# A rewritten instruction order on four engines, and one more fp32 down product, in an attention and mixture-of-experts kernel

## The chip, the cores and the metric

The kernel runs on all 8 cores of one Trainium2 chip. Each core works alone, on one half of one of four sequences. The metric is the device time of one execution in microseconds (us), that of the slowest core.

## The reference

`x` is 4 sequences of 1024 rows of 128 numbers, in fp32. A layer of attention with a distance bias and a normalisation come first, then a layer of shared and routed experts and a second normalisation:

```
f = x @ W + b
a = softmax(f @ f.T + 0.01 * clip(|i - j|, 0, 10))
x1 = layernorm(x + a @ f)
g = sigmoid(x1 @ gate_w + gate_b); the 2 largest of 16 are kept, divided by their sum
e_k = (silu(x1 @ wg_k) * (x1 @ wu_k)) @ wd_k        for 16 experts of inner width 64
out = layernorm(x1 + shared(x1) + sum_k g_k * e_k)
```

The shared expert has the same form as a routed one, with no gate.

## The kernel before

Every core owns 512 rows and attends to all 1024 of its sequence. The five engines run programs of their own, written out by hand as lists of calls of small helpers; semaphores order them against each other. So the order of work on each engine is the order of its list: PE's in lines 589 to 677, ScalarE's (ACT) in 777 to 829, VectorE's (DVE) in 1027 to 1097, GpSimd's (POOL) in 324 to 364. The inputs are brought in by DMAs of the SP queue at the start, and the result goes out in two DMAs.

Most products are made from split operands: a number is kept as a rounded high part and the rest, the low part, both of type fp32r, and a product is high times high, low times high and high times low. PE runs an fp32r product in one pass. An fp32 product from unsplit operands takes two passes in the records. A split costs a copy to fp32r (ACT or POOL) and a subtraction (DVE or POOL).

The expert stage works on the transposed x1 (128 x 512, two halves of 256 columns). Two experts are stacked to a pair, which makes 8 pairs of inner width 128. For pairs 0 to 5 each half is a piece of its own, pairs 6 and 7 are one piece of 512 columns each: 14 pieces. `PIECES` gives the banks of PSUM of each. Pieces 0 to 5 are the first halves, 6 to 11 the second ones, 12 and 13 the pairs 6 and 7. For each piece PE makes the gate product (`gate_of`, L475) and the up product (`up_of`, L488), three products each (`three`, L468 to L473); `gate_up` is both. ACT applies silu (`silu`, L726), DVE multiplies by the up product (`gated`, L985). `shared_up` does the same for the shared expert. A bank that is used again is waited for by semaphore: `su_ok` counts the calls of `gated`, `sg_ok` those of `silu`.

The router runs among these pieces. PE makes the logits of each half (`logits`, L457, which needs the transposed x1 of that half: `transpose_x1`, L451). DVE and ACT work out the sigmoid from a silu, find the two largest, add them (`top_sum`, L962), and split the gates (`gates_high` on ACT, `gates_low` on DVE, L979). PE transposes them (`transpose_gates`, L505), ACT copies the result (`keep_gates`, L738), and PE spreads one gate per expert over a pair's rows (`spread_gates`, L513). DVE weighs each pair by them (`weigh`, L992).

The down stage adds everything into two banks, one for each half of 256 columns: twice x1 (`residual`, L530), the shared expert (`shared_down`, L539), and the pairs. For the split pairs `down_high` (L551) makes two products from the high part of the hidden values, `down_low` (L557) one from the low part. ACT makes the high parts (`h_high`, L734), and the low ones come from POOL (L359) or, for the pairs in `DVE_LO`, from DVE (`h_low`, L997). `SPLIT_DN` says how many pairs are split; pair 7 is not, it is multiplied in fp32 by `down_full` (L564). The down weights are centred (`centre_dn`, L307) and split (`split_dn`, L316) on POOL.

The tail takes the sum of squares (ACT `squares`, PE `sum_squares` L569), the variance on DVE (`variance2`), the power -0.5 on POOL (`root` L301 for the first norm, L364 for the second), copies and transposes y (`keep_y`, `transpose_y`), scales it, and sends it out.

Of the kernel before, what the change touches and what calls it, by code (L numbers as in the profile page):

```python
# [33 lines left out]
def build(nc, S, E, I):  # L34
# [6 lines left out]
    NB = S // BANK  # L41
    TB = BANK // P
    SG_SLOTS = 4
    SPLIT_DN = QN - 1
    N_WARM = 10
    ROWS = P // (2 * E)
    assert OWN == BANK and 2 * I == P and 2 * E == 32 and HT == 2 and NB == 2
# [19 lines left out]
    with ExitStack() as ctx:  # L67
# [105 lines left out]
        N_PIECES = len(PIECES)  # L173

        W_WAS = [max([n for n, piece in enumerate(PIECES) if b in (piece[3], piece[5])], default=None) for b in W_BANK]
        DVE_LO = (1, 5, 6)

        def weighed(q):

# [80 lines left out]
        def _(pool):  # L260
# [40 lines left out]
            def root(half):  # L301

                cols = slice(half * HT, (half + 1) * HT)
                pool.wait_ge(eps_ok, half + 1)
                pool.tensor_tensor(rstd[:, cols], var_eps[:, cols], minus_half[:], ALU.pow).then_inc(rstd_ok, 1)

            def centre_dn(n):  # L307

                a, e = C_PARTS[n]
                pool.wait_ge(dn_sum_ok, n + 1)  # L310
                pool.tensor_scalar(dn_mean[:, a:e], dn_mean[:, a:e], 1.0 / P, None, ALU.mult).then_inc(dn_mean_ok, 1)
                pool.wait_ge(dn_mean_ok, n + 1)
                pool.tensor_tensor(dn_c[:, a:e, :], dn_raw[:, a:e, :], dn_mean[:, a:e].unsqueeze(2).broadcast_to([P, e - a, P]),
                                   ALU.subtract).then_inc(dn_c_ok, 1)
# [25 lines left out]
            split_up(7)  # L340
            split_up(8)
            pool.wait_ge(dn_in, 16)
            root(1)
            centre_dn(0)
            centre_dn(1)
            pool.wait_ge(dn_c_ok, len(C_PARTS))
            split_dn(0)
# [19 lines left out]
        def _(pe):  # L367
# [83 lines left out]
            def transpose_x1(half):  # L451
                pe.wait_ge(x1_ok, half + 1)
                for j in range(HT):
                    last = pe.transpose(bank(X1_BANK[half], j * P, (j + 1) * P), x1[:, half * HT + j, :], ident[:])
                last.then_inc(x1T_ps, 1)

            def logits(half):  # L457

                pe.wait_ge(x1T_lo_ok, half + 1)
                pe.wait_ge(const_ok, 2)  # L460
                for t in range(half * HT, (half + 1) * HT):
                    rows = slice(t * P, (t + 1) * P)
                    pe.matmul(bank(Z_BANK, t * 2 * E, (t + 1) * 2 * E), x1T_hi[:, rows], gw[:], start=True, stop=False)
                    last = pe.matmul(bank(Z_BANK, t * 2 * E, t * 2 * E + E), x1T_lo[:, rows], gw[:, 0:E], start=False,
                                     stop=True)
                last.then_inc(z_ps, 1)
# [20 lines left out]

            def up_of(n):  # L488
                q, a, e, _, _, u_bank, u_col, (_, was) = PIECES[n]
                if was is not None:  # L490
                    pe.wait_ge(su_ok, was + 1)
                three(bank(u_bank, u_col, u_col + e - a), up_at(q) + 1, a, e).then_inc(up_ps, 1)

            def gate_up(n):
                gate_of(n)
                up_of(n)

            def shared_up(a, e):
                pe.wait_ge(up_ok, SH_PART + 1)
                pe.wait_ge(x1_ok, 1)  # L500
                last = three(bank(M_BANK, a, e), U_SHARED, a, e)
                if e == OWN:
                    last.then_inc(sh_ps, 1)
# [47 lines left out]
            def down_high(q, half):  # L551
                pe.wait_ge(dn_lo_ok, dn_part(q))
                pe.wait_ge(h_hi_ok, q + 1)
                pe.matmul(bank(D_BANK[half], 0, HALF), dn_hi[:, q, :], h_hi[:, q, half_of(half)], start=False, stop=False)  # L554
                pe.matmul(bank(D_BANK[half], 0, HALF), dn_lo[:, q, :], h_hi[:, q, half_of(half)], start=False, stop=False)  # L555

            def down_low(q, half):  # L557
                wait_h_lo(q)
                last = pe.matmul(bank(D_BANK[half], 0, HALF), dn_hi[:, q, :], h_lo[:, q, half_of(half)], start=False,  # L559
                                 stop=q == SPLIT_DN - 1)  # L560
                if q == SPLIT_DN - 1:
                    last.then_inc(d_ps, 1)

            def down_full(q, half):  # L564
                pe.wait_ge(dn_c_ok, len(C_PARTS))
                pe.wait_ge(h_ok, q + 1)
                pe.matmul(bank(D_BANK[half], 0, HALF), dn_c[:, q, :], h[:, q, half_of(half)], start=False, stop=False)
# [46 lines left out]
            gate_up(0)  # L614
            gate_up(1)
            gate_up(2)
            gate_up(3)
            logits(0)
            transpose_x1(1)
            shared_up(0, HALF)  # L620
            gate_up(4)
            logits(1)
            gate_up(5)
            gate_up(6)
            gate_up(7)
            shared_up(HALF, OWN)
            gate_up(8)
            gate_up(9)
            gate_up(10)
# [9 lines left out]
            residual(0)  # L639
            shared_down(0)  # L640
            down_high(0, 0)
            down_high(1, 0)
            residual(1)
            shared_down(1)
            down_high(0, 1)
            down_high(1, 1)
            spread_gates(4)
            spread_gates(5)
            spread_gates(6)
            spread_gates(7)  # L650
            down_low(0, 0)
            down_low(0, 1)
            down_high(2, 0)
            down_high(2, 1)
            down_low(1, 0)
            down_low(1, 1)
            down_high(3, 0)
            down_high(3, 1)
            down_low(2, 0)
            down_low(2, 1)  # L660
            down_high(4, 0)
# [2 lines left out]
            down_low(3, 1)  # L664
            down_high(5, 0)
            down_high(5, 1)
            down_high(6, 0)
            down_high(6, 1)
            for half in range(2):
                down_low(4, half)  # L670
                down_low(5, half)
                down_full(7, half)
                down_low(6, half)
            sum_squares(0)
            sum_squares(1)
            transpose_y(0)
# [3 lines left out]
        def _(act):  # L680
# [40 lines left out]
            def silu_logits():  # L721
                act.wait_ge(safe_ok, 1)
                act.activation(silu_z[:].rearrange("p t e -> p (t e)"), safe_z[:].rearrange("p t e -> p (t e)"),
                               ACT.Silu).then_inc(silu_z_ok, 1)

            def silu(n):  # L726
                q, a, e, g_bank, g_col, *_ = PIECES[n]
                act.wait_ge(gate_ps, n + 1)
                act.wait_ge(up_ps, n + 1)
                if n >= SG_SLOTS:  # L730
                    act.wait_ge(su_ok, n - SG_SLOTS + 1)
                act.activation(sg[:, n % SG_SLOTS, 0:e - a], bank(g_bank, g_col, g_col + e - a), ACT.Silu).then_inc(sg_ok, 1)  # L732
# [5 lines left out]
            def keep_gates():  # L738
                act.wait_ge(gT_ps, 1)
                act.activation(gT[:], bank(Z_BANK), ACT.Copy).then_inc(gT_ok, 1)  # L740
# [61 lines left out]
            x1_high(1)  # L802
            silu(3)
            silu(4)
            silu(5)
            silu_logits()
            silu(6)
            silu(7)
            silu_shared()
            silu(8)  # L810
            silu(9)
            silu(10)
            gates_high()
            silu(11)
            keep_gates()
            silu(12)
            shared_high()
            h_high(0)
            silu(13)
# [2 lines left out]
            h_high(3)  # L822
            h_high(4)
            h_high(5)
            h_high(6)
            squares(0)
            squares(1)
            norm2(0)
# [3 lines left out]
        def _(dve):  # L832
# [124 lines left out]
            def two_largest():  # L957

                dve.wait_ge(fill_ok, 2)
                dve.wait_ge(top_all_ok, QT)  # L960
                dve.tensor_copy(top[:, :, 0:2], top_all[:, :, 0:2]).then_inc(top_ok, 1)
                dve.tensor_tensor(top_sum[:], top_all[:, :, 0], top_all[:, :, 1], ALU.add).then_inc(sum_ok, 1)  # L962
                dve.wait_ge(top_ok, 1)
                for t in range(QT):
                    dve.match_replace(rest[:, t, :], top[:, t, :], sig[:, t, :], -2.0).then_inc(rest_ok, 1)
                dve.wait_ge(sum_ok, 1)
                dve.reciprocal(top_rcp[:], top_sum[:]).then_inc(top_rcp_ok, 1)
# [87 lines left out]
            gated(0)  # L1055
            norm1(1)
            gated(1)
            x1_low(1)
            gated(2)
            gated(3)  # L1060
            keep_logits()
            safe_logits()
            gated(4)
            reciprocal_logits()
            logistic()
            clip_sigmoid()
            gated(5)
            largest()
            gated(6)
            two_largest()  # L1070
            gated(7)
            pick()
            gated(8)
            gated(9)
            gates_low()
            shared_gated()
            gated(10)
            gated(11)
            weigh(0)
            gated(12)  # L1080
            weigh(1)
            weigh(2)
            gated(13)
# [4 lines left out]
            weigh(6)  # L1088
            weigh(7)
            h_low(5)  # L1090
            h_low(6)
            keep_y(0)
            variance2(0)
            variance2(1)
            keep_y(1)
            norm2(0)
            norm2(1)

# [63 lines left out]
```

## Time and profile before

| | us |
|---|---|
| median of the 3 runs | 59.03 |
| the 3 runs | 56.91, 59.03, 59.38 |
| the profiled execution | 56.94 |
| span of its slowest core (core 5) | 55.1 |
| spans of the other cores | 53.4 (core 4), 54.9 to 55.0 |
| PE busy on core 5 | 48.6 (88% of the span) |
| DVE, ACT, POOL busy | 37.7, 29.9, 32.8 |

The span runs from the first to the last instruction of a core; the execution's own time also holds what lies around it. Times in the trace count from the start of the span. A record of a PE product lasts longer than the step to the next one, since products are pipelined.

### The profile page before, as it was taken

The numbers are of one execution on the slowest core, as the hardware profiler recorded it, in microseconds if no ns is written. First come the engines' busy times: TensorE is split into PE (matmuls) and PEld (weight loads), VectorE is DVE, ScalarE is ACT, GpSimd is POOL, SyncE is SP. The second block draws the span as 40 slices with busy tenths as digits, with TensorE's granted clock in tenths as the row PEclk, the third lists the DMA queues.
The fourth block names the chain that finished last, engine by engine and source line by source line (L and its number), as shares of the span: only waits on it lengthen the run. The fifth ranks groups of instructions, "written<-read, shape, count | busy, mean of one in ns | idle before, by whom it ended". The sixth has DMA issues, their size and how long they took to land.

```text
span 55.1 us, 1009 instructions; the slowest of 8 cores (53.4 to 55.1 us)
## 1 busy us (share of the span) xinstructions
PE 48.6 (88%) x312; PEld 39.0 (71%) x312; DVE 37.7 (68%) x102; ACT 29.9 (54%) x59; POOL 32.8 (59%) x53
## 2 busy tenths in 40 slices
PE   4999999998999989999999999984979599999700
PEld 2335476876899969967999999955437579997400
DVE  0000656886997799956964989999696959954520
ACT  1704672899956689425444267452884746605220
POOL 6400368780998999897299899600059597800900
PEclk9999999999999999999999999999999999999985
DMA  0499899998510000000000000000000000000022
GB/s 0 89 306 286 129 200 283 264 262 317 218 51 0 0 0 12 0 0 0 0 0 0 6 0 0 0 6 0 12 0 6 0 0 0 0 0 0 0 95 95
DMA packets 2021, 3.63 MB, mean 66 GB/s; under 512 B 224, under 2 KB 1120, under 8 KB 2016
## 3 DMA queue, kind: packets, MB, share of 16 engines
q1 hardware_dynamic: 1872, 3.47, 22.2%
q10 hardware_dynamic: 144, 0.10, 0.9%
q8 instruction: 2, 0.03, 0.2%
q14 instruction: 3, 0.02, 0.1%
HBM read 3.31 MB, written 0.26 MB: 65 GB/s over the span
## 4 chain that ended last, share of the span: by engine, by line
PE 62%; DVE 19%; issue 7%; ACT 6%; DVEq 0%; ACTq 0%
PE ps L370 10%; DVE h L989 4%; PE ps L436 4%; PE ps L432 4%; PE ps L470 3%; PE ps L433 3%; PE ps L559 3%; PE ps L554 3%; PE ps L473 3%; PE ps L555 3%; PE ps L471 3%; ACT prob L703 2%; DVE scored L858 2%; DVE pT_lo L865 2%; PE ps L383 2%
## 5 line engine op out<-in xcount | busy, mean ns | idle before, releaser
L470 PE MATMUL ps<-x1T_hi,up_hi 128*128 128x256 f32 (+1 forms) x30 | 9.4, 314 | 0.4 <-DVE h L989 0.4
L732 ACT ACTIVATE sg<-ps 128x256 f32<-128x256 f32 (+1 forms) x14 | 5.8, 414 | 5.9 <-PE ps L473 5.5
L473 PE MATMUL ps<-x1T_lo,up_hi 128*128 128x256 f32 (+1 forms) x30 | 9.0, 299 | 0.0
L471 PE MATMUL ps<-x1T_hi,up_lo 128*128 128x256 f32 (+1 forms) x30 | 8.9, 296 | 0.0
L298 POOL TENSOR_TENSOR up_lo<-up_raw,up_hi 128x256 fp32r<-128x256 f32 (+1 forms) x9 | 6.4, 707 | 0.7
L470 PEld LDWEIGHTS ps<-x1T_hi,up_hi 128*128 128x128 f32 x30 | 5.7, 189 | 1.3 <-DVE h L989 0.8
L989 DVE TENSOR_TENSOR h<-sg,ps 128x256 f32<-128x256 f32 (+1 forms) x14 | 6.1, 451 | 0.7 <-ACT sg L732 0.5
L370 PE MATMUL ps<-const-bfloat16-1.0 128*128 128x512 bf16 x14 | 5.6, 559 | 0.8 <-PEq L1151 0.8
L473 PEld LDWEIGHTS ps<-x1T_lo,up_hi 128*128 128x128 f32 x30 | 5.6, 188 | 0.3
L359 POOL TENSOR_TENSOR pT_lo<-h,pT_hi 128x512 fp32r<-128x512 f32 x4 | 5.1, 1290 | 1.1 <-ACT pT_hi L736 1.0
L471 PEld LDWEIGHTS ps<-x1T_hi,up_lo 128*128 128x128 f32 x30 | 5.7, 189 | 0.0
L865 DVE TENSOR_TENSOR pT_lo<-ps,pT_hi 128x512 fp32r<-128x512 f32 x8 | 5.1, 683 | 0.4 <-ACT pT_hi L709 0.4
L858 DVE CUSTOM_DVE_ANT_0 scored<-ps,bias 128x1024 f32<-128x1024 f32 x4 | 4.9, 1223 | 0.7 <-PE ps L408 0.4
L703 ACT ACTIVATE prob<-scored,nmax 128x1024 f32<-128x1024 f32 x4 | 4.6, 1159 | 1.4 <-DVE nmax L858 1.1
L709 ACT ACTIVATE pT_hi<-ps 128x512 fp32r<-128x512 f32 x8 | 4.2, 593 | 0.7 <-PE ps L418 0.7
L418 PE MATMUL ps<-ident,prob 128*128 128x128 f32 x32 | 4.3, 276 | 0.3 <-ACT prob L703 0.3
L354 POOL TENSOR_TENSOR hs<-hf_sh,hs 64x512 fp32r<-64x512 f32 x1 | 1.3, 1272 | 5.2 <-ACT hs L775 5.2
L432 PE MATMUL ps<-pT_hi,x_hi 128*128 128x256 f32 x16 | 4.1, 287 | 0.3 <-DVE pT_lo L865 0.3
L296 POOL CAST up_hi<-up_raw 128x256 fp32r<-128x256 f32 (+1 forms) x9 | 3.5, 385 | 1.5 <-DMA up_raw<-up 1.5
L554 PE MATMUL ps<-pT_hi,dn_hi 128*128 128x256 f32 x14 | 3.7, 287 | 0.6 <-ACT pT_hi L736 0.6
L835 DVE COPY ac<-ps 128x129 f32<-128x129 f32 x1 | 0.3, 294 | 5.7 <-PE ps L376 5.7
L995 DVE TENSOR_TENSOR h<-h,ps 128x512 f32<-128x512 f32 x5 | 3.4, 684 | 1.1 <-PE ps L524 1.1
(128 smaller groups left out, 126.6 us busy)
## 6 DMA issues: line engine op xcount, KB each, us to landing
up_raw<-up SPq DMA_DIRECT2D x1, 576.0 KB, 9.6
dn_raw<-dn SPq DMA_DIRECT2D x1, 576.0 KB, 11.4
xT_sb<-xt SPq DMA_DIRECT2D x2, 256.0 KB, 4.3
xn_sb<-xn SPq DMA_DIRECT2D x2, 256.0 KB, 5.5
up_raw<-up SPq DMA_DIRECT2D x1, 512.0 KB, 10.4
out<-res SPq DMA_DIRECT2D x2, 128.0 KB, 1.7
const_sb<-const SPq DMA_DIRECT2D x1, 160.0 KB, 6.5
sel_raw<-sel SPq DMA_DIRECT2D x1, 128.0 KB, 10.3
```

What stands on the lines that cost most here:

```text
L298: pool.tensor_tensor(up_lo[:, a:e, :], up_raw[:, a:e, :], up_hi[:, a:e, :].bitcast(F32), ALU.subtract).then_inc(up_ok, 1)
L370: pe.matmul(bank(FILL_BANK), nc.const_aps.tensor(1.0, [P, P], BF16), nc.const_aps.tensor(1.0, [P, BANK], BF16), start=True, stop=True)
L432: pe.matmul(dst, x_hi[:, t, :], pT_hi[:, half, t, :], start=t == 0, stop=False)
L470: pe.matmul(dst, up_hi[:, u, :], x1T_hi[:, a:e], start=True, stop=False)
L471: pe.matmul(dst, up_lo[:, u, :], x1T_hi[:, a:e], start=False, stop=False)
L473: return pe.matmul(dst, up_hi[:, u, :], x1T_lo[:, a:e], start=False, stop=True)
L554: pe.matmul(bank(D_BANK[half], 0, HALF), dn_hi[:, q, :], h_hi[:, q, half_of(half)], start=False, stop=False)
L703: act.activation(prob[:, k % 2, :], scored[:, k % 2, :], ACT.Exp, bias=nmax[:, k:k + 1], scale=-1.0, accum_out=zsum[:, k:k + 1]).then_inc( ...
L732: act.activation(sg[:, n % SG_SLOTS, 0:e - a], bank(g_bank, g_col, g_col + e - a), ACT.Silu).then_inc(sg_ok, 1)
L858: dve.tensor_tensor_reduce(scored[:, k % 2, :], bank(E_BANK[k], 0, NB * BANK), bias[:, first:first + S], -1.0, 3.0e38, ALU.add, ALU.min, n ...
L865: dve.tensor_tensor(pT_lo[:, k // HT, blocks, c], bank(T_BANK[k] + h).rearrange("p (t s) -> p t s", t=TB), pT_hi[:, k // HT, blocks, c].bi ...
L989: dve.tensor_tensor(h[:, q, a:e], sg[:, n % SG_SLOTS, 0:e - a], bank(u_bank, u_col, u_col + e - a), ALU.mult).then_inc(su_ok, 1)
```

## The change

It reorders calls in the lists of PE, ACT, DVE and POOL, and in `up_of` it waits for the silu where the bank's former user had its gate product there. `top_sum` becomes a reduction over the two columns. `SPLIT_DN` falls from 7 to 6: pair 6 is no longer split on its way down, so its `h_high` and `h_low` and its share of `split_dn(2)` go, and `down_full(6, half)` takes the place of its `down_high` and `down_low`; `weigh(6)` writes to SBUF and no longer in place to its bank.

```diff
-    SPLIT_DN = QN - 1
+    SPLIT_DN = QN - 2
...
-        DVE_LO = (1, 5, 6)
+        DVE_LO = (1, 5)
... POOL
             pool.wait_ge(dn_in, 16)
+            centre_dn(0)
             root(1)
-            centre_dn(0)
             centre_dn(1)
... up_of(n)
-                if was is not None:
+                if was is not None and PIECES[was][5] != u_bank:
+                    pe.wait_ge(sg_ok, was + 1)
+                elif was is not None:
                     pe.wait_ge(su_ok, was + 1)
... PE
             gate_up(2)
-            gate_up(3)
             logits(0)
+            gate_of(3)
             transpose_x1(1)
-            shared_up(0, HALF)
+            up_of(3)
             gate_up(4)
             logits(1)
             gate_up(5)
+            shared_up(0, HALF)
+            shared_up(HALF, OWN)
             gate_up(6)
             gate_up(7)
-            shared_up(HALF, OWN)
             gate_up(8)
...
             down_high(0, 0)
-            down_high(1, 0)
             residual(1)
             shared_down(1)
             down_high(0, 1)
+            down_high(1, 0)
             down_high(1, 1)
             spread_gates(4)
             spread_gates(5)
             spread_gates(6)
             spread_gates(7)
-            down_low(0, 0)
-            down_low(0, 1)
-            down_high(2, 0)
-            down_high(2, 1)
-            down_low(1, 0)
-            down_low(1, 1)
-            down_high(3, 0)
-            down_high(3, 1)
+            for q in (2, 3):
+                down_high(q, 0)
+                down_high(q, 1)
+                down_low(q - 2, 0)
+                down_low(q - 2, 1)
...
             down_high(5, 0)
             down_high(5, 1)
-            down_high(6, 0)
-            down_high(6, 1)
             for half in range(2):
+                down_full(6, half)
+                down_full(7, half)
                 down_low(4, half)
                 down_low(5, half)
-                down_full(7, half)
-                down_low(6, half)
... ACT
             silu(4)
+            silu_logits()
             silu(5)
-            silu_logits()
+            silu_shared()
             silu(6)
             silu(7)
-            silu_shared()
             silu(8)
             silu(9)
+            gates_high()
             silu(10)
-            gates_high()
             silu(11)
+            silu(12)
             keep_gates()
-            silu(12)
             shared_high()
             h_high(0)
             silu(13)
...
             h_high(5)
-            h_high(6)
... DVE
-                dve.tensor_tensor(top_sum[:], top_all[:, :, 0], top_all[:, :, 1], ALU.add).then_inc(sum_ok, 1)
+                dve.tensor_reduce(top_sum[:], top_all[:, :, 0:2], AX.X, ALU.add).then_inc(sum_ok, 1)
...
+            gated(2)
             x1_low(1)
-            gated(2)
             gated(3)
             keep_logits()
             safe_logits()
-            gated(4)
             reciprocal_logits()
             logistic()
             clip_sigmoid()
+            gated(4)
+            largest()
             gated(5)
-            largest()
+            two_largest()
             gated(6)
-            two_largest()
+            pick()
             gated(7)
-            pick()
             gated(8)
             gated(9)
             gates_low()
+            gated(10)
             shared_gated()
-            gated(10)
             gated(11)
+            gated(12)
             weigh(0)
-            gated(12)
             weigh(1)
...
             h_low(5)
-            h_low(6)
             keep_y(0)
             variance2(0)
+            keep_y(1)
             variance2(1)
-            keep_y(1)
```

## Rows read from the trace of the kernel before

**Rows 1.** PE in order of time, core 5: start, duration (us), line, operands, count, idle time before.

```profile
28.86 0.44 PE L454 MATMUL ps<-ident,x 128*128 128x128 f32 x2
...
36.59 0.40 PE L473 MATMUL ps<-x1T_lo,up_hi 128*128 128x512 f32 x1
37.88 0.63 PE L509 MATMUL ps<-ident,g_hl 128*128 128x128 f32 x4 [0.89 <-DVE g_hl L982]
...
38.82 0.39 PE L473 MATMUL ps<-x1T_lo,up_hi 128*128 128x512 f32 x1
39.20 0.59 PE L524 MATMUL ps<-gT,sel_r 32*128 32x512 f32 x4
...
40.29 0.39 PE L473 MATMUL ps<-x1T_lo,up_hi 128*128 128x512 f32 x1
41.06 0.51 PE L470 MATMUL ps<-x1T_hi,up_hi 128*128 128x512 f32 x1 [0.38 <-DVE h L989]
...
42.46 0.28 PE L555 MATMUL ps<-pT_hi,dn_lo 128*128 128x256 f32 x1
43.34 0.36 PE L554 MATMUL ps<-pT_hi,dn_hi 128*128 128x256 f32 x1 [0.60 <-ACT pT_hi L736]
...
50.13 1.24 PE L578 MATMUL ps<-const-float32-1.0,y_sq 128*128 128x1 f32 x8
```

**Rows 2.** DVE in order of time, core 5.

```profile
22.39 0.44 DVE L903 TENSOR_SCALAR var_eps<-mean_var 128x2 f32<-128x2 f32 x1
...
26.93 0.17 DVE L903 TENSOR_SCALAR var_eps<-mean_var 128x2 f32<-128x2 f32 x1
...
27.98 0.73 DVE L908 TENSOR_SCALAR x<-ps,mean_var,rstd 128x128 f32<-128x128 f32 x2 [0.49 <-POOL rstd L305]
...
34.27 1.00 DVE L962 TENSOR_TENSOR top_sum<-top_all 128x4 f32<-128x4 f32 x1
...
37.31 0.42 DVE L982 TENSOR_TENSOR g_hl<-gate,g_hl 128x256 fp32r<-128x256 f32 x1
```

**Rows 3.** DVE and PE in order of time on core 4.

```profile
33.31 0.16 DVE L962 TENSOR_TENSOR top_sum<-top_all 128x4 f32<-128x4 f32 x1
...
36.25 0.63 PE L509 MATMUL ps<-ident,g_hl 128*128 128x128 f32 x4 [0.29 <-DVE g_hl L982]
```

**Rows 4.** POOL in order of time, core 5.

```profile
22.07 0.74 POOL L298 TENSOR_TENSOR up_lo<-up_raw,up_hi 128x256 fp32r<-128x256 f32 x1
...
27.24 0.70 POOL L305 TENSOR_TENSOR rstd<-var_eps,minus_half 128x2 f32<-128x2 f32 x1 [1.31 <-DVE var_eps L903]
...
28.22 1.04 POOL L313 TENSOR_TENSOR dn_c<-dn_raw,dn_mean 128x512 f32<-128x512 f32 x1
...
34.19 1.06 POOL L321 TENSOR_TENSOR dn_lo<-dn_c,dn_hi 128x384 fp32r<-128x384 f32 x1
...
50.93 1.41 POOL L364 TENSOR_TENSOR rstd<-var_eps,minus_half 128x2 f32<-128x2 f32 x2 [2.97 <-DVE var_eps L1017]
```

**Rows 5.** Groups by line and shape: count, busy us, mean ns of one, idle.

```profile
L567 PE MATMUL ps<-h,dn_c 128*128 128x256 f32 x4 | 1.2, 378 | 0.0
...
L881 DVE TENSOR_REDUCE dn_mean<-dn_raw 128x4 f32<-128x512 f32 x1 | 0.7, 667 | 0.0
```

**Rows 6.** ACT in order of time, core 5.

```profile
38.55 0.60 ACT L740 ACTIVATE gT<-ps 128x512 fp32r<-128x512 f32 x1 [1.08 <-PE ps L509]
39.29 0.60 ACT L732 ACTIVATE sg<-ps 128x512 f32<-128x512 f32 x1 [0.15 <-DVE h L989]
...
52.51 0.37 ACT L753 ACTIVATE res<-ps,rstd 128x128 f32<-128x128 f32 x1 [0.39 <-PE ps L586]
```

**Rows 7.** The chain that ended last, down stage, core 5: start, us, what.

```profile
48.60 0.12 PE ps L555
...
48.96 0.43 PE ps L567 x2
```

**Rows 8.** The page's granted TensorE clock in 40 slices of the span, in tenths.

```profile
PEclk9999999999999999999999999999999999999985
```

## The prediction

> **What bounds the kernel now.** I read the cores first, then the chain of waits, then the four compute engines in order of time from 20 us on. The profiled execution took 56.94 us and its slowest core spans 55.1 us, so 1.8 us lie outside; its time stands 3.5% under the median of the three runs shown (59.03) and beside the lowest (56.91). I work in this execution's own time, on core 5. TensorE (PE) is the bound in general, busy for 88% of the span. It is held in three places of the expert stage. At 36.83 it has issued the last product of the gate half of piece 12 (36.59 + 0.24, the step from one product of 512 columns to the next [rows 1]) and waits 1.05 us for the split gates, which VectorE (DVE) finishes at 37.73 [rows 1, 2]. At 40.53 (40.29 + 0.24) it waits for gated(12) before up_of(13), which starts at 41.06 [rows 1]. At 42.58 it waits for h_high(1), until 43.34 [rows 1]. After that it issues without a real gap until sum_squares starts at 50.13 [rows 1], and a tail of short dependent steps follows. What the reader is to see in the DVE rows: adding two columns of four numbers each takes 1.00 us on core 5 and ends with a GpSimd (POOL) subtraction that started at 34.19 and took 1.06 us [rows 2, 4]. On core 4 the same addition takes 0.16 us, and there PE waits only 0.29 us and transposes at 36.25 [rows 3]. Core 4, the shortest, spans 53.4 us. Its 1.7 us lead is partly older than the gates, but PE's idle time ahead of the gate transposes is 0.60 us shorter there (0.29 for 0.89 [rows 1, 3]), and from the transposes to the end of the span it needs 17.15 us where core 5 needs 17.22. So a shorter gate chain does reach the end of the span in the order of before.
>
> **The change, part by part.**
>
> *The gate chain on DVE.* The addition becomes a reduction over the two columns. The known prices are 0.16 (same size, core 4 [rows 3]), 1.00 (core 5 [rows 2]) and 0.67 for a reduction of 512 elements [rows 5]. I take 0.16, since this one reads 8 elements and has one input. The order also changes: gated(4), (5), (6) each move one place back among the small operations. All six of gated(4) to (9) still lie between the logits and gates_low, so no DVE work leaves the chain, but the reciprocal now has nothing to hide its 0.12 us wait for the safe logits, and a few hundredths are lost likewise. I give 0.16 us for these, less 0 and more 0.4 as bounds. The split gates then end at 37.73 - 0.84 + 0.16 = 37.05, and PE could transpose 0.15 later as it does now, at 37.20.
>
> The Trainium skill bears on this edit (SBUF — State Buffer, "Who interferes with whom"): a DVE instruction with two SBUF inputs and a GpSimd instruction that reads SBUF exclude each other for the whole instruction, and a reduction never takes part. The trace agrees on the first half, 1.00 against 0.16; that the reduction is free no run here shows. By that page it is 0.16 whatever POOL does. If only the row of core 5 counted, it would be 1.00 and the split gates 0.84 later.
>
> *PE before the gates.* logits(0) and gate_of(3) now stand ahead of transpose_x1(1). Now PE reaches it at 28.86 without waiting [rows 1]; three products fewer (0.35) and one restart more (0.09, as behind any wait or transpose) bring it there at 28.60. The second norm gives x1 at 27.98 + 0.73 = 28.71 [rows 2], or some hundredths later (below), and PE follows its releaser by about 0.1: it waits 0.2 to 0.3 and transposes at about 28.86, as now. up_of(3) fills the place of the shared product's first half, so logits(1) stays at 30.23. The three products of that half (0.35) come later: PE reaches the gate transposes at 36.83 + 0.35 = 37.18. Both feeders meet at 37.20. Against 37.88 [rows 1] that is -0.68.
>
> *centre_dn(0) ahead of root(1) on POOL.* POOL is idle for 1.31 us before root(1), which starts at 27.24 [rows 4]. A mean (0.3) and the centring (1.04 [rows 4]) fill this to 27.2, so root(1) isn't late by them. But var_eps on DVE now runs beside the centring. Alone it takes 0.17; beside a POOL subtraction it took 0.44 and ended with it, at 22.8 [rows 2, 4]. Starting at 26.93 [rows 2] it would end at 27.23 in place of 27.10, and root(1) and norm1(1) slip 0.07; x1 is there at 28.78, which hardly moves PE's 28.86. The bound above is the whole centring beside it, 0.3. split_dn(2) loses a block; POOL is done with the down weights near 33.6 and not at 35.25, long before the first down product (42.3). Nothing.
>
> Here the skill speaks against the change (same page and section): a tensor_scalar from SBUF to SBUF can run in a mode that holds the port pair shared with GpSimd, so it blocks or is blocked. The trace agrees, 0.44 against 0.17. By the page the moved centring costs up to 0.3 on the second norm; without it nothing.
>
> *keep_gates behind silu(12) on ScalarE (ACT).* This is the loss. Now ACT copies the transposed gates first (38.55, 0.60 [rows 6]) and runs silu(12) after that. In the new order silu(12) is first, and it needs up_of(12), which PE issues behind the transposes. With T the start of the transposes: the last product of up_of(12) ends at T + 1.33 (38.82 + 0.39 - 37.88 [rows 1]), silu(12) starts 0.07 later (39.29 is 0.08 behind it now [rows 6]), the copy 0.50 after it, takes 0.60, and PE follows 0.05 later: spreads at T + 2.55. Now they are at T + 1.32 [rows 1]. So they start at 39.75 and not at 39.20: +1.23 on this link, +0.55 in all. PE stands idle from 38.35 to 39.75. What waits for it is weigh(0) (40.27, not 39.72); behind it h_high(0), the shared split and h_lo(0) move too, and I find the latest of these at 41.6, before down_high(0, 0) wants it.
>
> *up_of(13) waits for sg_ok.* Its bank's last reader is silu(12), which ended at 39.1 in the new order. From the spreads to the end of gate_of(13) it is 1.33 us (39.20 to 40.53 [rows 1]); up_of(13) follows at once with three products, 0.70. The wait (40.53 to 41.06, and 0.10 of restart behind it [rows 1]) goes: -0.63. What is late next is PE itself: residual(0) comes at 39.75 + 2.03 = 41.78, and not at 41.86.
>
> *down_high(1, 0) behind residual(1), shared_down(1), down_high(0, 1).* Six products (0.70) now stand where PE waited 0.76 (42.58 to 43.34 [rows 1]) for h_high(1). residual(1) needs weigh(2), ready at 42.1; PE comes at 42.5. h_high(1) is ready at 43.1 and wanted at 43.2. So 0.76 and 0.09 of restart go: -0.85. Then the weigh products start some 0.75 earlier on DVE, and each later input has 0.1 us or more in hand: h_high(4) 45.82 for 45.95, h_lo(3) 46.24 for 46.42, h_lo(4) 47.5 for 48.0. The rest is PE alone.
>
> *The seventh pair in fp32.* Per half, three products of 0.117 (0.12 in the chain) go and one of 0.43 comes [rows 5, 7]: 2 x (0.43 - 0.35) = +0.16. ACT's h_high(6) (0.6) and DVE's h_low(6) (0.68) go, both beside PE: nothing. Bounds: if two fp32 products in a row didn't overlap, each half of one would take 2 x 0.378 [rows 5], and the four together 1.3 more than I count; below, they can't go under the 0.35 that they replace.
>
> *keep_y(1) ahead of variance2(1).* The copy of the second half and its transposes no longer stand behind the second variance. The end is then set by the second power on POOL, which ends at 50.93 + 1.41 = 52.34 [rows 4]; the last ACT step, which now waits for its transpose, starts at 52.38 and not at 52.51 [rows 6]: -0.13.
>
> **Sum.** -0.68 + 1.23 - 0.63 - 0.85 + 0.16 - 0.13 = -0.90. 56.94 - 0.90 = 56.04, a ratio of 0.984. On the median of the runs shown that is 59.03 x 0.984 = 58.1. About 2% is what a measurement can tell from no change.
>
> **Rivals.**
>
> *The gate chain isn't shortened* (chance 0.13). The reduction is held or dear: the gates come 0.84 later, and nothing behind hides it, since PE is already idle for them: 56.9, no change. For it: the price was never seen. Against it: one input, and POOL should be done 0.3 us before it starts.
>
> *Fewer small holds* (0.22). The slowest core has its first var_eps held (0.44, [rows 2]), which costs it 0.27, and the restarts and gaps of the down stage are worth 0.2. Without both the time is 56.04 - 0.47 = 55.6, faster by 2.4%. Against it: the landings of the inputs decide which core is held, and one of eight cores leads now.
>
> *The two fp32 pairs in a row don't overlap* (0.06): 57.3, slower by 0.6%. Against it: the two passes of the eighth overlap now.
>
> *Slower, by the clock* (0.05). PE's idle time at the gates grows from 1.05 to 1.40 us. Through the first the granted clock stayed at its upper level, 2.4 GHz; it falls in the last two slices alone (8 and 5 tenths), in which PE has stopped and which mix in the level of 1.2 GHz [rows 8]. If the longer idle brings the lower level from the spreads to the end of up_of(13) only, these 2.03 us double: 56.04 + 2.0 = 58.1 (59.03 x 1.02 = 60.2 on the median), slower by 2%; the kernel is slower than before as soon as the clock is down for over 0.9 us of issue. Against it: two idle spells of about 1 us now leave no mark.
>
> **Chances.** My forecast with small errors either way has 0.50, the four rivals 0.46, and 0.04 is left for a late wait I haven't seen. Faster by over 2%: 0.22 and 0.06 of my own case's edge, 0.28. Slower by over 2%: 0.05 and 0.03, 0.08. The rest, 0.64, is within 2%. In the profiled execution's time the cases that hold 8 in 10 and more lie from 55.5 (0.1 under the best) to 57.3. The runs shown of one kernel lie 4% apart, and a new median can fall near either end: I carry the ratio to the median (58.1) and let the range reach from 55.5 to 59.4, where a kernel without gain would show its highest run.
>
> **What would show it.** The addition's line at 0.16 us; the gate transposes at 37.2 with little idle time; the copy of the gates behind silu(12), and 1.2 to 1.5 us of PE idle time ahead of the spreads, released by ACT; no wait of up_of(13) on DVE, none of down_high(1, 0); two fp32 pairs at 0.43 a half each; sum_squares near 49.4. A wait of over 0.3 us in the down stage, a clock under 1.00 behind the spreads, or transposes at 37.9 would prove me wrong.

## The result, and the profile after

The changed kernel took 56.57 us (median of 9 runs, 56.35 to 60.02); the kernel before 58.5 us (9 runs, 56.91 to 59.38). The ratio of the two is 0.9875, 95% interval 0.9826 to 0.9924: faster by 1.2%, less than the 2% that the prediction took as its limit. That is 0.7 us of 57.3 us (56.57 / 0.9875); I had forecast 0.90 us, a ratio of 0.984. In some executions of a kernel the cores of a die show a lower granted clock (0.84 for 1.00), or one core starts some 2 us late, and the ratios leave these executions out, which the medians don't. The forecast on the median, 58.1, was carried from 59.03 and lies 1.5 us over the measured one; the forecast in the profiled execution's own time, 56.04, stands against 56.62.

The profiled execution: spans of 53.7 to 54.8 us (53.4 to 55.1 before). Its slowest core is core 7. TensorE in order of time there:

```profile
24.87 0.38 PE L454 MATMUL ps<-ident,x 128*128 128x128 f32 x2
...
29.24 0.44 PE L454 MATMUL ps<-ident,x 128*128 128x128 f32 x2
...
37.26 0.40 PE L473 MATMUL ps<-x1T_lo,up_hi 128*128 128x512 f32 x1
37.56 0.63 PE L511 MATMUL ps<-ident,g_hl 128*128 128x128 f32 x4
...
38.49 0.39 PE L473 MATMUL ps<-x1T_lo,up_hi 128*128 128x512 f32 x1
40.11 0.51 PE L526 MATMUL ps<-gT,sel_r 32*128 32x512 f32 x4 [1.22 <-ACT gT L738]
...
43.35 0.28 PE L557 MATMUL ps<-pT_hi,dn_lo 128*128 128x256 f32 x1
43.52 0.35 PE L556 MATMUL ps<-pT_hi,dn_hi 128*128 128x256 f32 x1
...
44.16 0.51 PE L526 MATMUL ps<-gT,sel_r 32*128 32x512 f32 x4
...
47.55 1.03 PE L569 MATMUL ps<-h,dn_c 128*128 128x256 f32 x4
48.23 0.59 PE L561 MATMUL ps<-pT_lo,dn_hi 128*128 128x256 f32 x2
...
49.76 1.24 PE L580 MATMUL ps<-const-float32-1.0,y_sq 128*128 128x1 f32 x8
```

Against [rows 1]: the 0.89 us of idle time at the gate transposes is gone. The 0.38 before up_of(13) and the 0.60 before down_high(1, 0) are gone too. In their place stands one wait of 1.22 us ahead of the spreads (the products of `spread_gates`), released by ScalarE's copy of the gates. The other engines on the same core, first VectorE:

```profile
27.29 0.32 DVE L900 TENSOR_SCALAR var_eps<-mean_var 128x2 f32<-128x2 f32 x1
...
34.33 0.17 DVE L958 COPY top<-top_all 128x8 f32<-128x8 f32 x1
34.41 0.15 DVE L959 TENSOR_REDUCE top_sum<-top_all 128x4 f32<-128x8 f32 x1
...
36.99 0.42 DVE L979 TENSOR_TENSOR g_hl<-gate,g_hl 128x256 fp32r<-128x256 f32 x1
```

GpSimd:

```profile
26.54 1.04 POOL L313 TENSOR_TENSOR dn_c<-dn_raw,dn_mean 128x512 f32<-128x512 f32 x1
27.69 0.73 POOL L305 TENSOR_TENSOR rstd<-var_eps,minus_half 128x2 f32<-128x2 f32 x1
...
33.25 0.74 POOL L321 TENSOR_TENSOR dn_lo<-dn_c,dn_hi 128x256 fp32r<-128x256 f32 x1
```

ScalarE:

```profile
38.97 0.60 ACT L730 ACTIVATE sg<-ps 128x512 f32<-128x512 f32 x1 [1.54 <-DVE h L986]
39.46 0.59 ACT L738 ACTIVATE gT<-ps 128x512 fp32r<-128x512 f32 x1
...
52.01 0.37 ACT L751 ACTIVATE res<-ps,rstd 128x128 f32<-128x128 f32 x1 [0.27 <-POOL rstd L364]
```

The sum of the two largest takes 0.15 us and not 1.00 [rows 2]. var_eps runs beside the centring and ends with it (27.61 and 27.58). The copy of the gates stands behind silu(12) where it stood ahead of it [rows 6].

Cores start their chains at different times, as their inputs land at different times (before, ScalarE's first copy of an input is let go by its DMA at 4.15 us on core 4 and at 4.69 on core 5): the first transposes of x1 come at 24.03 to 24.92 us after, and at 23.51 to 24.50 before. So I compare stages within a core. From here on a stage is the time from the start of one TensorE row to the next: A from the first transposes of x1 to the second, B from there to the gate transposes, C to the first spreads, D to the second spreads, E to sum_squares. At a clock of 0.98 and over, B to E together repeat within 0.04 us from core to core of one kernel, core 4 of the kernel before apart. In us:

| kernel | A | B | C | D | E | B to E |
|---|---|---|---|---|---|---|
| before, core 5 | 4.36 | 9.02 | 1.32 | 5.50 | 5.43 | 21.27 |
| before, core 4 | 4.39 | 8.35 | 1.31 | 5.51 | 5.43 | 20.60 |
| changed, core 7 | 4.37 | 8.32 | 2.55 | 4.05 | 5.60 | 20.52 |

Seven of the eight cores of the kernel before are like core 5, core 4 alone has the shorter B. From core 5 before to core 7 after the stages B to E change by -0.70, +1.23, -1.45 and +0.17, -0.75 in all, and then -0.13 in the tail: from sum_squares to the last step of ScalarE it is 2.25 us (49.76 to 52.01) and not 2.38 (50.13 to 52.51 [rows 1, 6]).

### The profile page after: what moved, and what is told of

Read it like the earlier page. It is cut to its first block, busy times and chain, and to the rows that moved or that the text cites. A ratio compares the mean times of both kernels' runs of the same rounds, so it can differ in the third digit from the quotient of the medians.

```text
span 54.8 us, 1003 instructions; the slowest of 8 cores (53.7 to 54.8 us)
## 1 busy us (share of the span) xinstructions
PE 48.6 (89%) x310; PEld 39.1 (71%) x310; DVE 37.4 (68%) x101; ACT 29.4 (54%) x58; POOL 32.2 (59%) x53
## 4 chain that ended last, share of the span: by engine, by line
PE 47%; DVE 22%; DMA 8%; ACT 8%; issue 6%; POOL 3%; POOLq 1%; DVEq 0%
DMA wt_sb<-wt 8%; ACT prob L701 5%; PE ps L432 4%; DVE h L986 4%; PE ps L436 4%; PE ps L433 3%; PE ps L556 3%; PE ps L569 3%; PE ps L561 3%; PE ps L557 3%; DVE scored L855 2%; DVE pT_lo L862 2%; PE ps L418 2%; PE ps L383 2%; PE ps L470 2%
## 5 line engine op out<-in xcount | busy, mean ns | idle before, releaser
L992 DVE TENSOR_TENSOR h<-h,ps 128x512 f32<-128x512 f32 x6 | 4.0, 681 | 0.3 <-PE ps L526 0.3
L418 PEld LDWEIGHTS ps<-ident,prob 128*128 128x128 f32 x32 | 3.5, 141 | 0.8 <-ACT prob L701 0.8
L433 PE MATMUL ps<-pT_hi,x_lo 128*128 128x256 f32 x16 | 4.0, 281 | 0.0
```

Of the source, the lines that this page charges most:

```text
L418: last = pe.transpose(bank(T_BANK[k] + h, j * P, (j + 1) * P), prob[:, k % 2, t * P:(t + 1) * P], ident[:])
```

## The experiments

Each run below gives its ratio to the kernel before, where enough executions were timed, and its stages. For a run made from the changed kernel, compare them with 0.9875 and with the table's last row. An instruction is called held where it takes longer than alone and ends with an instruction of another engine.

**1. ScalarE's order at the gates.** From the changed kernel:

```diff
             silu(11)
-            silu(12)
             keep_gates()
+            silu(12)
             shared_high()
```

> The changed kernel with keep_gates ahead of silu(12) on ScalarE again. Theory (the order on ScalarE costs 1.23 us at the gates and a part of it reaches the end): from the gate transposes to the spreads 1.3 us and not 2.55; then the low part of the shared hidden values holds shared_down(0) by some 0.3 us, as ScalarE and GpSimd make it no earlier than before; end 0.7 to 0.8 us earlier than the changed kernel. Rival (what is lost at the spreads is hidden anyway, VectorE and GpSimd set the down stage): under 0.3 us.

0.9776 (0.9708 to 0.9844), 55.76 us. C is 1.31, D 4.70, E 5.58, B to E 19.90: 0.62 us better than the changed kernel. The expected wait for the low part of the shared hidden values is there, on core 5:

```profile
40.66 0.39 PE L544 MATMUL ps<-hs,dn_hi 128*128 128x256 f32 x1 [0.21 <-POOL hs L354]
```

So the moved copy costs 1.23 us where it stands and half of it at the end. The other half was hidden behind waits that come back without it (D grows from 4.06 to 4.70), and the 0.62 are a little under the 0.7 to 0.8 expected.

**2. The same, and VectorE's order there.** On top of run 1:

```diff
             gated(11)
-            gated(12)
             weigh(0)
+            gated(12)
             weigh(1)
```

> As the one before, and on VectorE weigh(0) ahead of gated(12) again. Theory: weigh(0) some 0.8 us earlier, but the shared low part holds TensorE all the same: 0.8 us earlier than the changed kernel, within 0.1 of the run with ScalarE's order alone. Rival (VectorE's order is what the down stage waits for): 0.3 us or more better than ScalarE's order alone.

0.9772 (0.9696 to 0.9849). D is 4.51, so B to E is 19.72: 0.18 better than run 1, between the two expectations. The ratios of the two runs can't be told apart, the stages can. TensorE's wait for the shared low part is the same 0.21; what went is a second one, ahead of residual(1), which needs weigh(2): in run 1 on core 5 it starts 0.26 us behind the product in front of it and its successor 0.20 behind it, in run 2 it is 0.12 and 0.13.

In this order the new semaphore ahead of up_of(13) matters. On core 5, gated(12) and the first product of up_of(13):

```profile
39.62 0.68 DVE L986 TENSOR_TENSOR h<-sg,ps 128x512 f32<-128x512 f32 x1
...
39.82 0.39 PE L470 MATMUL ps<-x1T_hi,up_hi 128*128 128x512 f32 x1
```

gated(12) ends at 40.30, 0.48 us after up_of(13) has begun. By these two rows a wait for gated(12) would cost TensorE some 0.5 us there, which is an estimate: no run has this order with the old semaphore.

**3. The reduction alone**, in the kernel before:

```diff
-                dve.tensor_tensor(top_sum[:], top_all[:, :, 0], top_all[:, :, 1], ALU.add).then_inc(sum_ok, 1)
+                dve.tensor_reduce(top_sum[:], top_all[:, :, 0:2], AX.X, ALU.add).then_inc(sum_ok, 1)
```

> The kernel before with the addition of the two largest as a reduction, nothing else. GpSimd's subtraction for the down weights still runs beside it. Theory (one SBUF input, not held): the reduction at 0.16 us on every core; the gate transposes come when TensorE is free, 8.3 us behind the transposes of x1 and not 9.0, and the end 0.6 to 0.7 us earlier than before. Rival (a reduction is held too): 1.0 us as before, no change.

1.0005 (0.9956 to 1.0054): no gain, and the 0.6 to 0.7 us expected lie outside the interval. The reduction takes 0.14 to 0.16 us on every core, as expected, and still B is 9.05 to 9.06 on cores 0, 2 and 3, and 8.35 to 8.41 on the other five. Core 0, VectorE and GpSimd:

```profile
33.72 1.02 POOL L321 TENSOR_TENSOR dn_lo<-dn_c,dn_hi 128x384 fp32r<-128x384 f32 x1
...
33.78 0.99 DVE L961 COPY top<-top_all 128x8 f32<-128x8 f32 x1
...
34.69 0.15 DVE L962 TENSOR_REDUCE top_sum<-top_all 128x4 f32<-128x8 f32 x1
```

and core 1:

```profile
34.72 1.05 POOL L321 TENSOR_TENSOR dn_lo<-dn_c,dn_hi 128x384 fp32r<-128x384 f32 x1
...
34.73 0.17 DVE L961 COPY top<-top_all 128x8 f32<-128x8 f32 x1
...
34.80 0.15 DVE L962 TENSOR_REDUCE top_sum<-top_all 128x4 f32<-128x8 f32 x1
```

The hold has moved one instruction up, to the copy of the two largest. Where the copy starts 0.06 us behind the subtraction (cores 0, 2 and 3), it is held to the subtraction's end (0.99 us); where it starts within 0.02 of it, it isn't. The reduction itself is not held, though it runs wholly beside the subtraction on the other five cores. So the reduction does clear four cores more than before, where seven had the late gates. But the slowest core sets the time: three of eight are held, while two others (1 and 7) have their inputs late.

**4. The addition back**, in the changed kernel (the reverse of the diff above).

> The changed kernel with the addition of two operands in place of the reduction. Theory (the hold is a matter of what GpSimd does at that time, and it is done some 0.4 us before): 0.16 us, the same time as the changed kernel within 0.3%. Rival (the addition is slow in itself or held all the same): 1.0 us, the gate transposes 0.8 us later and the end 0.8 us later.

0.988 (0.9797 to 0.9963), the addition at 0.16 us on all cores, B 8.31 to 8.33. The reduction buys nothing in the new order: GpSimd's last subtraction is over 0.3 us before VectorE's copy begins.

**5. up_of(13) waits for gated(12) again**, in the changed kernel:

```diff
-                if was is not None and PIECES[was][5] != u_bank:
-                    pe.wait_ge(sg_ok, was + 1)
-                elif was is not None:
+                if was is not None:
                     pe.wait_ge(su_ok, was + 1)
```

> The changed kernel with up_of(13) waiting for gated(12) again. In the changed kernel silu(12) is followed by gated(12) well ahead of the spreads. Theory (in the new order gated(12) is done before gate_of(13) has been issued, so the new semaphore buys nothing by itself; what took the wait away is that gated(12) stands ahead of weigh(0)): no wait, the same time within 0.3%. Rival (my prediction's reading, the semaphore buys 0.6 us): TensorE waits about 0.4 us more for VectorE ahead of up_of(13) and the end is 0.4 to 0.6 us later.

0.9865 (0.9806 to 0.9923), D 4.06: no wait. VectorE on core 4:

```profile
38.33 0.69 DVE L984 TENSOR_TENSOR h<-sg,ps 128x512 f32<-128x512 f32 x1 [0.68 <-ACT sg L728]
```

and TensorE, the last product of gate_of(13) and the first of up_of(13):

```profile
39.85 0.40 PE L473 MATMUL ps<-x1T_lo,up_hi 128*128 128x512 f32 x1
40.08 0.40 PE L470 MATMUL ps<-x1T_hi,up_hi 128*128 128x512 f32 x1
```

gated(12) is done at 39.02, a whole microsecond before it is asked for. Here the old semaphore costs nothing; in the order of run 2 it would (above).

**6. down_high(1, 0) ahead of the six products again**, in the changed kernel:

```diff
             down_high(0, 0)
+            down_high(1, 0)
             residual(1)
             shared_down(1)
             down_high(0, 1)
-            down_high(1, 0)
             down_high(1, 1)
```

> The changed kernel with down_high(1, 0) ahead of residual(1), shared_down(1) and down_high(0, 1) again. Theory (these six products fill the wait for ScalarE's high part of pair 1): TensorE waits 0.6 to 0.8 us for it, and the end is 0.7 to 0.85 us later. Rival (the wait is made up later, since the weighing on VectorE sets the pace of the down stage): under 0.3 us later.

1.0018 (0.9956 to 1.008). D is 4.76 to 4.78, 0.71 more, and the wait is back, on core 5:

```profile
42.09 0.36 PE L556 MATMUL ps<-pT_hi,dn_hi 128*128 128x256 f32 x1 [0.61 <-ACT pT_hi L734]
```

By the ratio nothing is left of the gain without this edit; by the stages 0.04 us up to sum_squares, and 0.13 in the tail, which is within the ratio's interval.

**7. Pair 6 split again**, in the changed kernel:

```diff
-    SPLIT_DN = QN - 2
+    SPLIT_DN = QN - 1
...
-        DVE_LO = (1, 5)
+        DVE_LO = (1, 5, 6)
...
             down_high(5, 1)
+            down_high(6, 0)
+            down_high(6, 1)
             for half in range(2):
-                down_full(6, half)
                 down_full(7, half)
                 down_low(4, half)
                 down_low(5, half)
+                down_low(6, half)
... and h_high(6), h_low(6) behind those of pair 5
```

> The changed kernel with pair 6 split again: three products for each half in place of one in fp32, its high part from ScalarE and its low part from VectorE. Theory (only TensorE's own time counts): 0.16 us earlier on TensorE up to sum_squares, if the low part of pair 6, which comes last from VectorE, is there in time; no worse than 0.1 us later if it isn't. Rival (the fp32 product is what keeps VectorE's last subtraction off the end): 0.3 us or more later, with TensorE waiting for the low part of pair 6.

0.9811 (0.9733 to 0.9888); E is 5.41 to 5.43 and not 5.58 to 5.60. The pair in fp32 costs 0.17 us and hides nothing: VectorE's last low part comes in time. GpSimd's last subtraction is 384 columns wide again and ends 0.04 to 0.06 us after VectorE's copy begins; the copy takes 0.16 to 0.17 us all the same.

**8. centre_dn(0) behind root(1) again**, in the changed kernel.

> The changed kernel with centre_dn(0) behind root(1) again. Theory (the moved centring costs some hundredths at the second norm and buys only that GpSimd is done early): var_eps of the second half at 0.17 and not 0.32 us, GpSimd done with the down weights 1.2 us later, at about the time of the reduction, which isn't held; the same time within 0.3%. Rival (the early centring is what frees VectorE's gate chain): the gate transposes later by 0.3 us or more.

0.9851 (0.9799 to 0.9903). var_eps takes 0.17 us, A is 4.26 (4.37 with the change), B 8.34: 0.09 us better in A and B together. The reduction isn't held, and it hardly meets the subtraction; core 0:

```profile
33.49 0.18 DVE L958 COPY top<-top_all 128x8 f32<-128x8 f32 x1
...
33.58 0.15 DVE L959 TENSOR_REDUCE top_sum<-top_all 128x4 f32<-128x8 f32 x1
...
33.72 0.74 POOL L321 TENSOR_TENSOR dn_lo<-dn_c,dn_hi 128x256 fp32r<-128x256 f32 x1
```

Copy and reduction are done at 33.73, as the subtraction begins. So there is a third candidate beside the reduction and the early centring: the rest of the new order, in which the copy starts 5.09 us behind the second transposes of x1 where it was 5.34 (34.20 - 28.86) before. Runs 10 and 11 test it.

**9. keep_y(1) behind variance2(1) again**, in the changed kernel.

> The changed kernel with keep_y(1) behind variance2(1) again. Theory (the last scaling on ScalarE waits for its transpose then): 0.13 us more from the start of sum_squares to the last step of ScalarE, 2.38 and not 2.25 us. Rival (the copy's place is hidden behind the power on GpSimd anyway): 2.25 us.

It was timed once only, at 56.85 us. From sum_squares to the last step of ScalarE it is 2.37 us (48.73 to 51.10 on core 0): the edit is worth 0.12.

**10. Both cures undone**, in the changed kernel: the addition, and centre_dn(0) behind root(1).

> The changed kernel with both cures of the hold undone: the addition of two operands, and centre_dn(0) behind root(1). Theory (the new order of VectorE alone brings the copy and the addition some 0.1 us ahead of GpSimd's last subtraction, and who comes first isn't held): 0.16 us for both on all or nearly all cores, the gate transposes 8.3 us behind those of x1. Rival (it takes the reduction or the early centring): one of the two at 0.8 us or more, the gate transposes at 8.9 to 9.1 us.

It was timed once only, at 59.84 us. Cores 2, 3, 6 and 7, at a clock of 0.99 and over, show B 8.34 to 8.35; core 2:

```profile
33.83 0.20 DVE L958 COPY top<-top_all 128x8 f32<-128x8 f32 x1
...
33.94 0.15 DVE L959 TENSOR_TENSOR top_sum<-top_all 128x4 f32<-128x4 f32 x1
...
34.08 0.74 POOL L321 TENSOR_TENSOR dn_lo<-dn_c,dn_hi 128x256 fp32r<-128x256 f32 x1
```

Cores 0, 1, 4 and 5 had a granted clock of 0.84 to 0.85. There VectorE's chain is later against GpSimd's, and the copy comes second again; core 0:

```profile
35.26 0.74 POOL L321 TENSOR_TENSOR dn_lo<-dn_c,dn_hi 128x256 fp32r<-128x256 f32 x1
...
35.36 0.67 DVE L958 COPY top<-top_all 128x8 f32<-128x8 f32 x1
```

So the rest of the new order is enough at the full clock: the copy starts 0.23 to 0.25 us ahead of the subtraction, the addition 0.13 to 0.15. At the lower clock the copy is held again, but B doesn't show it: it is 9.21 to 9.22 on these four cores, and 9.20 to 9.22 on the cores of run 12 at the same clock, whose copy takes 0.16 to 0.17 us. Which part of the order counts (VectorE's, ScalarE's or TensorE's calls) no run takes apart.

**11. centre_dn(0) ahead of root(1) alone**, in the kernel before:

```diff
             pool.wait_ge(dn_in, 16)
+            centre_dn(0)
             root(1)
-            centre_dn(0)
             centre_dn(1)
```

> The kernel before with centre_dn(0) ahead of root(1), nothing else. GpSimd ends its last subtraction over 1 us earlier. Theory (what costs 0.84 us is the meeting with this subtraction): copy and addition at 0.16 us on every core, the gate transposes 8.35 us behind those of x1, the end 0.5 to 0.7 us earlier than before. Rival (they meet another of GpSimd's instructions instead, as the reduction's run showed for the copy): 8.9 to 9.1 us on some cores.

Its time is open: one execution of each kernel can be compared, 56.49 us and 57.47 for the kernel before. On cores 2 to 5 (clock 0.98) B is 8.35 to 8.41, where the reduction alone had left three cores at 9.06; core 2:

```profile
32.80 1.02 POOL L321 TENSOR_TENSOR dn_lo<-dn_c,dn_hi 128x384 fp32r<-128x384 f32 x1
...
34.04 0.17 DVE L961 COPY top<-top_all 128x8 f32<-128x8 f32 x1
...
34.11 0.16 DVE L962 TENSOR_TENSOR top_sum<-top_all 128x4 f32<-128x4 f32 x1
```

GpSimd is done 0.2 us before the copy begins. So this edit alone does what the reduction alone could not; by the stages it is worth 0.6 to 0.7 us of B.

**12. The better parts together**: runs 1, 2 and 7 in one kernel.

> The changed kernel with keep_gates ahead of silu(12) on ScalarE, weigh(0) ahead of gated(12) on VectorE, and pair 6 split again. Theory (the parts add up by stages): 1.31 us from the gate transposes to the spreads, 4.50 from there to the second spreads, 5.41 from there to sum_squares, 0.95 us less than the changed kernel in all, ratio to the kernel before 0.965 to 0.975. Rival (with the stages in front shortened, the low part of pair 6 comes too late from VectorE): 0.3 us or more of it lost to a wait ahead of the last down_low.

Its time isn't settled, nor is the ratio of 0.965 to 0.975 expected: each of its 8 executions (58.01 to 59.47 us) had cores at a clock of 0.82 to 0.85. The stages of core 1 (clock 0.979) are the expected ones:

```profile
28.88 0.44 PE L454 MATMUL ps<-ident,x 128*128 128x128 f32 x2
...
37.20 0.63 PE L511 MATMUL ps<-ident,g_hl 128*128 128x128 f32 x4
...
38.52 0.59 PE L526 MATMUL ps<-gT,sel_r 32*128 32x512 f32 x4
...
43.02 0.50 PE L526 MATMUL ps<-gT,sel_r 32*128 32x512 f32 x4
...
48.44 1.24 PE L580 MATMUL ps<-const-float32-1.0,y_sq 128*128 128x1 f32 x8
```

B to E is 19.56 us, 0.96 less than the changed kernel, and there is no wait for the low part of pair 6. The best kernels with a ratio are those of runs 1 and 2, at 0.978 and 0.977 of the kernel before. On core 1 gated(12) runs here too while up_of(13) begins (39.65 to 40.33, and 39.84).

## Why the prediction was right, and where it wasn't

*The sum.* Forecast -0.90: -0.77 up to sum_squares and -0.13 in the tail. Measured in the stages -0.75 and -0.13. The ratio, 0.9875, asks for 0.7; its interval (0.4 to 1.0 us) holds both. The two profiled executions differ by 0.32 us only (56.94 and 56.62): the slowest core's first transposes of x1 came at 24.87 after and at 24.50 before, and from the last step of ScalarE to the end of the span it is 2.8 us after and 2.6 before. The first goes with the landing of the inputs (ScalarE's first copy of an input begins at 5.18 us after, 4.69 before); the cause of the second is open.

*The gates at 37.20, -0.68.* Right in size (B 9.02 to 8.32, -0.70), and both feeders do meet: TensorE is free at 37.50 on core 7 and transposes at 37.56, the gates are split at 37.41. Wrong in its cause. I gave the gain to the reduction. Run 3 has it alone and gains no time, run 4 lacks it and loses nothing. What removes the hold is that VectorE's copy and sum no longer fall into GpSimd's last subtraction: they come ahead of it by the new order (runs 8 and 10), or behind its end by the early centring (runs 4 and 11). The size came out because these two parts of the change do what I had credited to a third, and that is luck. The prediction had the early centring down as worth nothing for the gates, though its rival says that GpSimd should be done 0.3 us ahead (it was: 33.99, and the copy started at 34.33). I had looked at the sum alone, and not at the copy in front of it, which the same hold can catch (run 3). On core 5 of the kernel before the copy got through, so that no row showed it held:

```profile
34.20 0.16 DVE L961 COPY top<-top_all 128x8 f32<-128x8 f32 x1
```

Nor did I read core 4 rightly, which gave me the price of 0.16. Its addition [rows 3] began 0.08 us behind the same subtraction of its own GpSimd, as on core 5, and it was GpSimd that took longer:

```profile
33.23 1.14 POOL L321 TENSOR_TENSOR dn_lo<-dn_c,dn_hi 128x384 fp32r<-128x384 f32 x1
```

*The two places that cite the Trainium skill.* The Trainium skill (SBUF — State Buffer, "Who interferes with whom") says that a reduction never contends with GpSimd, and that a copy from SBUF to SBUF can. The traces agree: the reduction took 0.14 to 0.16 us beside the subtraction (run 3), and a copy was held for 0.99 us (run 3, core 0). I cited that section for the sum and for var_eps, and did not apply it to the copy. The prediction says that no run yet showed a reduction to be free. The trace of before did: dn_mean's reduction takes 0.67 us on all eight cores, beside whatever GpSimd is doing. On core 5 it runs beside a subtraction:

```profile
16.65 0.75 POOL L298 TENSOR_TENSOR up_lo<-up_raw,up_hi 128x256 fp32r<-128x256 f32 x1
...
16.95 0.67 DVE L881 TENSOR_REDUCE dn_mean<-dn_raw 128x4 f32<-128x512 f32 x1
```

*centre_dn(0), nothing to 0.07.* It costs 0.09 (run 8), var_eps 0.32 against 0.17: as forecast in kind, a little more in size, and inside the bound of 0.3.

*keep_gates behind silu(12), +1.23.* C is 2.55, as worked out, and 1.23 longer. Run 1 shows that the copy's place does it, and that only 0.62 of it reach the end.

*up_of(13), -0.63, and down_high(1, 0), -0.85.* Together -1.48; D fell by 1.45. The first went for another reason than I gave, so that its size is luck too: run 5 puts the old semaphore back and no wait returns. gated(12) stands ahead of weigh(0) and the spreads are late, so that it is done in time. In run 2, where neither is so, gated(12) overlaps up_of(13), and there the semaphore has a use. The second is shown by run 6, 0.71 of it.

*fp32, +0.16.* 0.17 (run 7). *keep_y(1), -0.13.* 0.12 (run 9).

*The rivals.* The gate chain that isn't shortened came true only for the reduction by itself. Of the fewer small holds one came: the slowest core's first var_eps takes 0.17 us (at 23.00 on core 7) where it took 0.44 [rows 2]. But it stands ahead of stage A, and the later inputs outweighed it; the down stage was as forecast. Two fp32 pairs that don't overlap (1.03 us for four passes, at 47.55 on core 7, so they do), and a lower clock from the idle spell at the gates (the profile's page reads 9 tenths in all slices but the last, which is 7) didn't happen.

## What to carry to other kernels

When an instruction is slow because another engine holds it, changing the instruction may hand the hold to its neighbour; look at all that run within the other engine's long instruction, and move the long one away. An order that wins a race by 0.1 us can lose it when a clock changes (run 10), though there it cost no time. In an order written by hand an item that waits (here silu(12)) must not stand ahead of one that a whole engine waits for. Credit each edit by undoing it alone: here two of the edits that the sum praised, the reduction and the semaphore, were worth nothing in the changed kernel, and one, down_high(1, 0), was worth 0.71 us beside a whole gain of 0.88. And credit it again when the order changes: the semaphore gets its use in the better order of run 2.

## What the runs showed of the hardware

A few hundredths of a microsecond decide who is held. The copy took 0.16 to 0.17 us where it began up to 0.04 us behind the subtraction (kernel before, all eight cores, and five of run 3), and 0.99 us at 0.06 behind (the other three). The starts in the records don't settle it alone: of the additions that began 0.07 to 0.11 us behind in the kernel before, seven were held (0.99 to 1.00 us) and that of core 4 was not (0.16, at 0.08). The stages B to E of one kernel, taken together, repeat within 0.04 us from core to core, at equal clock and hold, while the landing of the inputs spreads the cores by 0.9 us and more; so a change of 0.1 us shows in the stages of one profile, where the interval of a ratio here reaches some 0.3 us or more to each side.
